# The order of the last tile's two products in step 0 of a top-p graph network

### What does this kernel compute?

```python
h = jnp.maximum(_layernorm(x, axis=-1), 0.0)
S = adj + jnp.eye(n); R = S / jnp.clip(S.sum(axis=1, keepdims=True), 1e-12)
Z = 0; Xf, Xa = (h, h)
for s in range(2):
    A = _adj_from_feats(Xa, W1, W2, W3)   # logits = (Xa W1) W2 (Xa W3).T, kept to the
                                          # top 0.9 of the softmax's mass, softmax again
    Xf = R @ Xf
    Xa = A @ Xa
    Z = Z + (Xf @ U1s[s] + Xa @ U2s[s])
Y = h + Z
out = x + (Y - mu) * jax.lax.rsqrt(var + LN_EPS) * gamma + beta
```

### Which lines change?

The list puts adj's product ahead of the weights' product for tile 25 as for all others, and the queue of SyncE's loads and stores follows: the branch for two weights' products in a row goes, and the stores that belong to the last weights' product stand behind the loop.

```diff
-    order0 = []
-    for n in range(T - 1):
-        order0 += [("R", n), ("A", n)]
-    order0 += [("A", T - 1), ("R", T - 1)]
+    order0 = [(kind, n) for n in range(T) for kind in ("R", "A")]
     place = {b: k for k, b in enumerate(order0)}
...
             def after_A(n):
                 store_qk(1, n, qk_parts)
-                if ("R", n) != order0[-1]:
+                if n < T - 1:
                     store_z(n)
                     load_z(0, n + 1)
...
                     if before and before[0] == "A":
                         after_A(before[1])
-                elif before[0] == "A":
-                    store_xa(before[1])
-                    after_A(before[1])
+            store_xa(T - 1)
+            after_A(T - 1)
```

### What did one profiled run look like?

The page is one execution under the profiler, slowest core; times in us unless marked ns, Lnnn a source line. Parts: engine busy times, 40 slices in busy tenths (PEclk is TensorE's granted clock), DMA queues, the critical chain, the costliest instruction groups (busy, mean ns, idle before and its releaser), DMA issues. The chain is left out here.

```text
span 3347.1 us, 43375 instructions
## 1 busy us (share of the span) xinstructions
PE 2895.2 (86%) x13650; PEld 1474.1 (44%) x13650; DVE 2507.8 (75%) x5234; ACT 2088.3 (62%) x3231; POOL 1033.3 (31%) x865
## 2 busy tenths in 40 slices
PE   4559995799999999999976467999999999999997
PEld 3424552355555555555532233444444444444443
DVE  4386768767676767676735888888888888888882
ACT  4434442344454545444426566999999999999961
POOL 3401211121111111121200005555546464646464
PEclk7679997899999999999988788999999999999999
DMA  5311211121222212121205011222222222222222
GB/s 187 98 44 64 98 61 47 54 98 64 83 79 73 89 67 94 64 98 64 95 30 175 22 47 58 81 92 82 91 82 89 91 82 92 91 92 80 91 86 73
DMA packets 150853, 271.38 MB, mean 81 GB/s; under 512 B 28940, under 2 KB 48908, under 8 KB 147209
## 3 DMA queue, kind: packets, MB, share of 16 engines
q1 hardware_dynamic: 150536, 267.89, 24.3%
HBM read 188.60 MB, written 79.23 MB: 80 GB/s over the span
## 5 line engine op out<-in xcount | busy, mean ns | idle before, releaser
L589 ACT ACTIVATE ring<-pT 128x512 f16<-128x512 f32 (+1 forms) x546 | 307.6, 563 | 761.2 <-PE pT L1121 760.2
L763 DVE SCALAR_TENSOR_TENSOR masked<-E,cols 128x3327 bf16<-128x3327 f32 x166 | 615.8, 3710 | 22.2 <-POOL E L444 8.0
L1135 PE MATMUL pA<-XA,ring 128*128 128x512 f16 x1352 | 517.2, 383 | 61.7 <-ACT XN L606 61.7
L1136 PE MATMUL pA<-XA,ring 128*128 128x512 f16 x1352 | 516.7, 382 | 0.0
L1137 PE MATMUL pA<-XA,ring 128*128 128x512 f16 x1352 | 516.4, 382 | 0.0
L1111 PE MATMUL pL<-K,qs 128*128 128x512 bf16 (+1 forms) x1092 | 266.0, 379 | 157.1 <-DVE E L752 125.6
L1072 PE MATMUL pZ<-U,xT 128*128 128x512 f32 x832 | 375.9, 595 | 3.5 <-DMA U<-in_L_gnn_U_dram 2.9
L431 POOL TENSOR_TENSOR xah<-XN,xah 128x512 f16<-128x512 f32 x26 | 98.0, 3768 | 840.7 <-ACT XN L606 840.7
L595 ACT ACTIVATE ring<-pT 128x512 f16<-128x512 f32 (+1 forms) x546 | 309.4, 567 | 0.0
L444 POOL TENSOR_TENSOR E<-masked,E 128x512 f32<-128x512 bf16 (+1 forms) x126 | 133.2, 1093 | 515.8 <-DVEq L1031 515.8
L1121 PE MATMUL pT<-ident,E 128*128 128x128 f32 x1144 | 179.5, 277 | 125.2 <-DVE cols L997 54.1
(11 more groups left out here) (197 smaller groups left out, 5534.5 us busy)
## 6 DMA issues: line engine op xcount, KB each, us to landing
U<-in_L_gnn_U_dram SPq DMA_DIRECT2D x54, 1024.0 KB, 5.2
AD<-in_adj_dram SPq DMA_DIRECT2D x25, 1663.5 KB, 7.3
rt_dram<-ring SPq DMA_DIRECT2D x156, 256.0 KB, 2.3
U<-rt_dram SPq DMA_DIRECT2D x156, 256.0 KB, 2.7
zt<-h_plus_z SPq DMA_DIRECT2D x52, 256.0 KB, 2.9
h_plus_z<-XN SPq DMA_DIRECT2D x26, 256.0 KB, 2.3
xa_next<-xah SPq DMA_DIRECT2D x26, 256.0 KB, 2.0
h_plus_z<-zt SPq DMA_DIRECT2D x26, 256.0 KB, 2.3
```

Source lines behind the costliest of these rows:

```text
L589: nc.scalar.activation(ring[slot][:, 0:m, 0:P], pT[c % 2][:, 0:m, :], ACT.Copy).then_inc(hi_made, 1)
L763: nc.vector.scalar_tensor_tensor(out=choice[:, 0:N], in0=e, scalar=c["t"], in1=e, op0=ALU.is_gt, op1=ALU.mult, accum_out=c["mass"])
L1135: nc.tensor.matmul(acc[:, :], w[:, 0:P], xhi, start=(b == 0), stop=False)
L1136: nc.tensor.matmul(acc[:, :], w[:, 0:P], xlo, start=False, stop=False)
```

### How long did it take before?

| | us |
|---|---|
| median of three runs | 3341.21 |
| lowest and highest | 3339.8, 3349.9 |
| the profiled execution's own time | 3349.11 |
| its span in the profile | 3347.1 |
| PE busy | 2895.2 (86%) |
| VectorE (DVE) busy | 2507.8 (75%) |
| ScalarE (ACT) busy | 2088.3 (62%) |
| GpSimd (POOL) busy | 1033.3 (31%) |

### Did it help?

The edit hardly moved the run time (-0.33%).

| | before | after |
|---|---|---|
| median of 7 runs, side by side | 3343.97 us | 3332.59 us |
| lowest and highest | 3337.44, 3349.9 | 3329.49, 3334.95 |
| ratio | | 0.9967 (0.9957 to 0.9977) |
| span of the profiled execution | 3347.1 us | 3329.0 us |

The change takes 11.4 us off, 0.33%. The wait of the earlier trace rows has no counterpart. These are the two longest waits of PE from 1650 to 1800 us after the change (waiter, releaser: total us, times, longest); the line of the old mask wait is gone and a wait for K has taken its place.

A forecast was written before the change was run, and what follows sets the result against it. The prediction took the end of step 0 to be bound first by TensorE's wait for a mask; 21.9 + 2.6 + 1.2 - 15.7 - 2 = 8 us less gave 3333 us, between 3326 and 3342.

The forecast's parts named there:

- The largest chance, 0.57: Whole kernel: chance 0.57 for a time within 0.3%, against 0.36 for faster and 0.07 for slower by over 0.3%.
- The wait of 21.9 us goes: End of step 0, tile 25's first transpose: TensorE's 21.9 us wait for VectorE's search disappears with adj's product first.
- The work that fills the hole: End of step 0: about 30 us of adj's product runs while tile 25's mask is made, so it is there in time.
- The slow clock behind that wait: After tile 25's mask wait: granted clock averages 0.68 over 20 us, half idle; an estimated 2.6 us lost, which goes.
- Work of 1.2 us moves behind the last product: End of step 0: work of about 1.2 us moves from ahead of the last product to behind it, entered as +1.2.
- The longer chain to the first logits: Seam to step 1: last accumulator's copy to first logits takes 24.8 us instead of 9.1 us, 15.7 us more.
- the product with U: Seam to step 1, in the chain behind the last product: the product with U takes 3.7 us.
- The key's product and copies behind it: Seam to step 1, in the chain to the first logits: about 2.2 us, an estimate.
- The load of K: Seam to step 1, last part of the chain: from K's load to the first logits 10.4 us.
- Logits at a lower clock: Start of step 1: TensorE, idle about 15 us before, meets the logits at a lower clock, costing about 2 us.
- A shift at the logits passes through to the end: Step 1: VectorE's search starts from the first logits, so the whole shift, 8 us less, reaches the kernel's end.
- The way to the slower side: Seam: K's load, caught among loads of rows and XA, lands 12 us later; kernel about 3345 us; slower by over 0.3%: 0.07.

### Why was the prediction right, and which of its steps were off?

The forecast was 3333 us with a range of 3326 to 3342 us; the changed kernel takes 3332.6 us. Measured side by side, the kernel before took 3344.0 us, so the change is worth 11.4 us (ratio 0.9967, 0.9957 to 0.9977) where the sum said 8. That the two times lie 0.4 us apart is luck: the gain came out 3.4 us larger than the sum, and the kernel before measured 2.8 us slower in these runs than in the runs that the forecast started from (3341.2 us). The largest chance, 0.57, stood on a difference within 0.3%; it came out at 0.33%, with an interval that reaches to both sides of that bound.

The main cause: with adj's product first, TensorE no longer stands idle for 21.9 us at tile 25's first transpose, waiting for VectorE's mask. Kept in the old order but given the mask early, the kernel reached the end of step 0 and the first logits of step 1 24.6 us sooner and took 3324.4 us, against 3344.8 us before. The gain is smaller than that because the keys that come out of tile 25's weights' product are needed by every logit of step 1, and their chain is no longer covered by adj's product: from the copy of the last accumulator to the first logits it is 26.4 us instead of 9.1 us.

Term by term, counted in each trace from an event that the change does not reach. Four profiles of the new order, with small edits behind or beside this stretch, agree within 0.4 us on the last copy of step 0, so the terms up to there are good to about that:

- The wait of 21.9 us goes: right. The changed kernel with tile 25's search cut short took 3331.2 us, as with the full search, so the mask is no longer waited for. The work that fills the hole, said to be about 30 us, is 26.3 us (between the last copies of tile 24's weights' product and tile 25's adj's product).
- The slow clock behind that wait, estimated at 2.6 us: right in size, though the forecast took the 20 us stretch around the end of the wait as half idle, and PE is busy for 11.69 us of it. In the kernel before, matmuls start 0.43 us apart, not 0.22, for the 5.0 us behind the wait, which makes 2.5 us. With the old order and an early mask 24.6 us went, which is 21.9 and 2.7. With the wait kept but filled with matmuls, the first accumulator after it was copied 2.4 us earlier. In the kernel before, the granted clock is 0.50 in the last 4 us of the wait and 1.00 from some 8 us after it. On the Trainium skill's page "TensorE: Matmul & The Clock Gate", Part 1, an idle array falls to 1.2 GHz and activity releases it; the trace agrees.
- Work of 1.2 us moves behind the last product: about right, but a term beside it was missing. Two weights' products in a row share one accumulator, and in the old order TensorE waited 2.1 us until ScalarE had copied it. With the products alternating that wait is gone. Up to the last copy the changed kernel gains 27.8 us; 24.6 of them are the hole, 2.1 this wait, and what is left, 1.1, is put down to the moved work. The sum had 25.7 us.
- The longer chain to the first logits, forecast at 15.7 us more: it is 26.4 - 9.1 = 17.3 us more. The term that was too small is the product with U, 3.7 us in the sum and 5.4 us in the trace, because the granted clock is 0.59 over the 4 us in which most of it runs. The key's product and copies behind it, an estimate of 2.2 us that no row stood behind, took 1.7 us (1749.07 - 1741.97 - 5.40). The load of K took 10.8 us from issue to the first logits, against 10.4 us forecast. Whether the product takes 3.7 or 5.4 us does not hang on the order of the list: it took 3.7 us in two of the seven profiles, one of each order, and 5.3 to 5.4 us in the other five.
- Logits at a lower clock, 2 us more: wrong. The stretch from the first logits to the start of VectorE's search is 13.6 us before and 13.7 us after. The changed kernel does begin its logits at a clock of 0.50; but the kernel before had a wait of 3.3 us for K there and a clock of 0.63 around it, so in this profile the price was being paid already. With the keys of the last tile left out, and hardly any wait ahead of the logits, the stretch is 12.3 us, so the price is about 1.4 us and not 2. Two other profiles of the old order did not pay it: with the early mask and with the wait filled with matmuls the stretch is 12.2 us, and the product with U ahead of it took 5.4 us and not 3.7. So this term is 0 in the pair compared here and may be up to 1.5 us in other executions.
- A shift at the logits passes through to the end: right in this case, and in part luck. VectorE also gained 1.6 us in its first search, where its waits for the logits of tile 2 fell from 5.5 to 3.9 us; the sum had nothing on this. A larger shift did not pass. With the last tile's keys left out of K the first logits came 18.6 us sooner, and VectorE's first mask only 7.9 us sooner (3325.3 us), because TensorE waited 15.8 us for tile 2's queries, which SyncE issued behind a long row of other loads. With those queries loaded earlier as well the first mask came 21.2 us sooner than in the changed kernel (3305.8 us).
- The way to the slower side, K's load caught among the loads behind it and 12 us later, did not come: the load took 10.8 us, against 10.4 us before. On the page "DMA: Bandwidth & Descriptors" of the Trainium skill, section "Queues, rings and completion order", each DMA engine takes the descriptors of one queue in the order in which they were issued. By that rule the loads issued behind K should hardly hold it up, and the trace agrees: the first load of rows was issued 4.8 us behind K, against 7.2 us before, and K took only 0.4 us longer.

The terms as measured: 27.8 - 17.3 - 0.1 + 1.6 = 12.0 us up to VectorE's first mask of step 1, where the traces differ by 12.0 us (215.5 and 203.5 us). The three misses (2.1 us left out, 1.6 us too little for the chain, 2 us too much for the clock) and the 1.6 us in the search add up to the step from 8 to 12 there. The distances to the end of the span differ by 13.2 us in the one profile of each, the medians by 11.4 us.

What stays open is the last two or three microseconds: over the masks of step 1 the difference wanders between 11.5 and 14.3 us. The changed kernel with tile 25's full search and the same kernel with the search cut short, between which no such difference is expected, lie up to 2.9 us apart over the same masks, so the profiles do not tell this wandering from scatter, nor do they firmly show the 1.6 us in the search. The times of these kernels alone bear out no single term to better than some 5 us.

### What carries over to other kernels?

When an item is moved in a list of work, price both of its ends: the wait that it used to cause, and the chain behind it that its old place used to cover. Here 27.8 us were won at one end and 17.3 us given back at the other, and a forecast from rows of the same chain elsewhere in the trace came within 4 us of the net. Before counting on a shift to reach the end, look for the next transfer in the issuing queue that the shifted work will need: a small load at the end of a long row of big ones swallowed more than half of an 18.6 us gain.

### What had not been expected of the hardware

- A short wait can cost nearly as much again in clock. With the wait for the mask filled with matmuls, the 2.1 us wait for an accumulator was followed by about 3.4 us in which matmuls of 512 columns started 0.43 us apart, not 0.22, and the next copy came 1.7 us later for it; in the kernel before the same 2.1 us wait was followed by none of this (granted clock 1.00 in the four microseconds around it and after it). The two spacings agree with the 426.7 and 215.7 ns that the Trainium skill gives in "TensorE: Matmul & The Clock Gate", Part 1, for the two levels of the clock. Likewise the last product with U of step 0 took 3.70 us in the kernel before and with the last tile's keys left out, but 5.28 to 5.40 us in the five other profiles, behind idle times of the same length. What decides between the two is not shown.
- The part of the kernel that no edit touched differed more between executions than the change was worth: VectorE's first addition of a Z stood at 273.2 to 285.0 us in the seven profiles, and the addition of tile 23's Z at 1644.9 to 1656.4 us. Nearly all of that arises in the first 285 us. Up to the end of step 0, events counted from a common point told terms of 2 us apart where ratios of medians had intervals of 7 to 14 us.
